# A graph network's second aggregation: gathered rows of y and a sort by source, or messages made on TensorE and added to DRAM by accumulating indirect DMAs

### Which function is being tuned?

```python
edge_index = stack([src, dst])
# L0: agg[dst] += h[src], linear layers, two batch norms
x = layernorm(x + L0(x, edge_index, ...))
# L1, the one that is changed: rows are src, columns are dst
support = x @ W                                        # called y below
gathered = support[dst] * edge_weight[:, None]
x = layernorm(x + segment_sum(gathered, src, N) + b)
# L2: three GCN layers, agg[dst] += (g * norm)[src]
x = layernorm(x + L2(x, edge_index, ...))
# L3: agg[dst] += relu(x[src] + edge_attr), then a feed-forward part
x = layernorm(x + L3(x, edge_index, edge_attr, ...))
```

### Which lines change?

The sort by src, the records, their scatter and read-back, the tables of stage 1, the store of y and the gather of its rows are gone. y stays in SBUF (in H), and the edges stay in the order of dst, so that each pair of a block and a tile needs 128 rows of y that lie in SBUF.

- Stage 0's tables now hold src and the weight of each edge of a pair too. During stage 0 VectorE finds, for every edge, whether an earlier edge of its block has the same src: if not, its target is row src, else a spare row (NP + its own number in the block).
- For each pair, TensorE spreads src over the partitions (ones times diagonal), VectorE compares it with src (times the weight), TensorE multiplies the one-hot of dst with that, ScalarE copies the product, TensorE multiplies it with the tile of y, and ScalarE copies the result to SBUF: row f is the sum of the messages of all edges of the pair whose src is that of edge f.
- GpSimd adds the 128 rows to one of two sums in DRAM with an accumulating indirect DMA, the pairs taking the two sums in turn; a DMA waits until the one before it on the same sum has landed.
- The sums are filled with zeros beforehand, and at the end read back tile by tile and added to X.

```diff
@@ -48,9 +48,9 @@
 
     assert WORDS == 2 * BATCH and SLOTS * W < 1 << 16 and B < 1 << 16 and SLOTS & (SLOTS - 1) == BANKS & (BANKS - 1) == 0
 
-    rec_dram = nc.dram_tensor("records_by_src", (B * P, REC), F32).ap()
+    sums = [nc.dram_tensor(f"sums_by_src{j}", (NP + P, D), F32).ap() for j in range(SUMS)]
     rec_u_dram = nc.dram_tensor("records_put_in_order", (KT * P * P, REC_U), I32).ap()
-    table = {k: nc.dram_tensor(f"table_{k}", (NP, D), F32).ap() for k in ("y", "g0", "g1", "g2", "x3")}
+    table = {k: nc.dram_tensor(f"table_{k}", (NP, D), F32).ap() for k in ("g0", "g1", "g2", "x3")}
     table["x"] = a["x"]
 
     with ExitStack() as ctx:
...
@@ -101,29 +101,29 @@
         bn_s = sb("bn_s", [P, 5, DH])
         unsorted = sb("unsorted", [1, 1], I32)
         dcol = sb("dcol", [P, 1])
-        cols = {k: sb(f"cols_{k}", [P, 6]) for k in ("dst", "src")}
+        cols = {"dst": sb("cols_dst", [P, 6])}
         cols_i = sb("cols_i", [P, 2], I32)
 
 
-        E1 = sb("E1", [P, max(2 * PAIRS + B, B * (REC + 1), EAS * D + B)])
-        rec_e = E1[:, 0:B * REC].rearrange("p (b w) -> p b w", w=REC)
-        slot_i = E1[:, B * REC:B * (REC + 1)].bitcast(I32)
-        idx["src"] = E1[:, 0:B].bitcast(I32)
-        dl["src"] = E1[:, B:B + PAIRS]
-        pair_w = E1[:, B + PAIRS:B + 2 * PAIRS]
+        E1 = sb("E1", [P, max(3 * PAIRS + PAIRS // 2, EAS * D + B)])
+        src_q, w_q = E1[:, 0:PAIRS], E1[:, PAIRS:2 * PAIRS]
+        to_q = E1[:, 2 * PAIRS:3 * PAIRS].bitcast(I32)
+        y_at = E1[0:1, 3 * PAIRS:3 * PAIRS + PAIRS // 2].bitcast(U16)
         EA = E1[:, 0:EAS * D].rearrange("p (s d) -> p s d", d=D)
         wnat3 = E1[:, 6 * D:10 * D].rearrange("p (q h d) -> p q h d", q=2, h=DH)
         eid = E1[:, EAS * D:EAS * D + B].bitcast(I32)
-        idx_ap = {"dst": idx["dst"][:, :], "src": idx["src"]}
-        dl_ap = {"dst": dl["dst"][:, :], "src": dl["src"]}
+        idx_ap = {"dst": idx["dst"][:, :]}
...
@@ -168,8 +153,17 @@
 
         aT0 = [tmp(0), tmp(1)]
         dg = [tmp(2)[:, 0:P], tmp(2)[:, P:2 * P]]
-        y_stage = [tmp(2), tmp(3), tmp(4), tmp(5)]
         c_bc = [tmp(3)[:, 0:P], tmp(3)[:, P:2 * P], tmp(4)[:, 0:P], tmp(4)[:, P:2 * P]]
+
+        zero = tmp(6)
+        assert NTMP >= 7
+
+
+        diag, eqw, cT = (ring[:, i * 2 * BATCH * P:(i + 1) * 2 * BATCH * P].rearrange("p (s j) -> p s j", j=P) for i in range(3))
+        rows_at = 3 * 2 * BATCH * P
+        rows = ring[:, rows_at:rows_at + 4 * BATCH * D].rearrange("p (s d) -> p s d", d=D)
+        part = ring[:, 0:4 * SUMS * D].rearrange("p (s d) -> p s d", d=SUMS * D)
+        assert rows_at + 4 * BATCH * D <= T * D
 
         def buf4(i):
             return [ring[:, (4 * i + j) * D:(4 * i + j + 1) * D] for j in range(4)]
@@ -189,10 +183,15 @@
 
         def landing(n, k):
 
+            n -= n > 1
             size = lambda kk: min(BATCH, B - kk * BATCH)
             g = k % GROUPS
             each = sum(size(kk) for kk in range(g, GB, GROUPS))
             return sm(f"gathered{g}"), 16 * (n * each + sum(size(kk) for kk in range(g, k + 1, GROUPS)))
+
+        def before_stage(n):
+
+            return n - (n > 1)
 
         def written(name):
             return sm(f"written_{name}"), 16 * T
...
@@ -283,19 +282,9 @@
             sp.wait_ge(sm("conv_weights"), 1)
             weights("c", "L1_gnn_W")
             row(bias[:, 1, :], "L1_gnn_b", sm("b_in"))
-            for t in range(T):
-                sp.wait_ge(sm("y_rows"), t + 1)
-                sp.dma_start(table["y"][t * P:(t + 1) * P, :], y_stage[t % 4]).then_inc(sm(f"y_out{t % 4}"), 16)
-
-            for i in range(4):
-                sp.wait_ge(sm(f"scattered{i}"), 16 * sum(b // 4 % 4 == i for b in range(B)))
-            sp.wait_ge(sm("z_product"), T)
-            full = (KT - 1) * P * P
-            load(rec_n[:, 0:KT - 1, :, :].rearrange("p j e w -> p j (e w)"),
-                 rec_dram[0:full, :].rearrange("(j p e) w -> p j (e w)", p=P, e=P), sm("rec_in"))
-            load(rec_n[0:KLAST, KT - 1, :, :].rearrange("p e w -> p (e w)"),
-                 rec_dram[full:B * P, :].rearrange("(p e) w -> p (e w)", e=P), sm("rec_in"))
-            relay(1)
+            for j in range(SUMS):
+                sp.dma_start(sums[j][0:NP, :].rearrange("(t p) d -> p t d", p=P),
+                             zero.unsqueeze(1).to_broadcast((P, T, D))).then_inc(sm("sums_in0"), 16)
 
             sp.wait_ge(sm("y_product"), T)
             weights("a", "L2_gnn_W1")
@@ -305,6 +294,13 @@
             sp.wait_ge(sm("z_shifted"), T)
             for i in range(3):
                 row(bias[:, i, :], f"L2_gnn_b{i + 1}", sm("b_in"))
+            for j in range(SUMS):
+                sp.wait_ge(sm(f"added{j}"), 16 * (PAIRS // SUMS))
+            for t in range(T):
+                if t >= 4 and t % 2 == 0:
+                    sp.wait_ge(sm("sum_kept"), t - 2)
+                for j in range(SUMS):
+                    load(part[:, t % 4, j * D:(j + 1) * D], sums[j][t * P:(t + 1) * P, :], sm(f"sums_in{t // 2 % 2}"))
             store_table("g0", lambda t: tile(H, t), sm("ln1_own"))
             relay(2)
             store_table("g1", lambda t: tile(H, t), sm("gcn_rows"))
...
@@ -442,21 +438,19 @@
             pool.wait_ge(sm("edges_ready"), 1)
             gather(0)
 
-            pool.wait_ge(sm("records_ready"), 1)
-            for b in range(B):
-                if b >= 16 and b % 4 == 0:
-                    pool.wait_ge(sm(f"scattered{b // 4 % 4}"), 64 * (b // 16))
-                pool.indirect_dma_start(
-                    out=rec_dram[:, :], out_offset=bass.IndirectOffsetOnAxis(ap=slot_i[:, b:b + 1], axis=0),
-                    in_=rec_e[:, b, :], in_offset=None).then_inc(sm(f"scattered{b // 4 % 4}"), 16)
-
-            pool.wait_ge(sm("seed_rows"), T)
-            link(gp.iota(scr["src"]["b"], [[1, PAIRS]], 0, channel_multiplier=0, allow_small_or_imprecise_dtypes=True))
-            pool.sem_inc(sm("constants"), 1)
-            for i in range(4):
-                pool.wait_ge(sm(f"y_out{i}"), 16 * len(range(i, T, 4)))
-            pool.wait_ge(sm("idx_ready"), 2)
-            gather(1)
+
+            pool.wait_ge(sm("rows_known"), 2)
+            pool.wait_ge(sm("sums_in0"), 16 * SUMS)
+            for k in range(QB):
+                pool.wait_ge(sm("rows_out"), k + 1)
+                for j in range(BATCH):
+                    q = k * BATCH + j
+                    if q >= SUMS:
+                        pool.wait_ge(sm(f"added{q % SUMS}"), 16 * (q // SUMS))
+                    pool.indirect_dma_start(
+                        out=sums[q % SUMS][:, :], out_offset=bass.IndirectOffsetOnAxis(ap=to_q[:, q:q + 1], axis=0),
+                        in_=rows[:, q % (4 * BATCH), :], in_offset=None, compute_op=ALU.add).then_inc(sm(f"added{q % SUMS}"), 16)
+
             for n, name in ((2, "g0"), (3, "g1"), (4, "g2")):
                 pool.wait_ge(*written(name))
...
@@ -585,26 +579,22 @@
             tile_starts(0, "dst")
             tile_pairs(0, "dst")
             pe.wait_ge(sm("idx_ready"), 1)
-            pair_tables(0, "dst", [dstf])
+            pe.wait_ge(sm("src_kept"), 1)
+            pair_tables(0, "dst", [dstf, srcf, w_n])
             pe.wait_ge(sm("tables_done"), 1)
             arm(0)
 
-            def sort_by_src(q):
-                if q == 56:
-                    tile_starts(1, "src")
-                if q == 59:
-                    tile_pairs(1, "src")
-                if q == 164:
-                    pe.wait_ge(sm("slots_known"), 1)
-                    turn_edges(slot_f, (4, 5)).then_inc(sm("rec_turned"), 1)
-                    turn_edges(dstf, (6, 7)).then_inc(sm("rec_turned"), 1)
-                if q == 170:
-                    pe.wait_ge(sm("rec_kept"), 1)
-                    turn_edges(srcf, (4, 5)).then_inc(sm("rec_turned"), 1)
-                    pe.wait_ge(sm("rec_kept"), 2)
-                    turn_edges(w_n, (6, 7)).then_inc(sm("rec_turned"), 1)
-
-            sum_pairs(0, sort_by_src)
+            def rows_of_pairs(q):
+                if q == 160:
+                    pe.wait_ge(sm("rows_known"), 1)
+                    for i in range(2):
+                        for j in range(KT):
+                            n = P if j < KT - 1 else KLAST
+                            last = pe.matmul(bank[4 + i][:, 0:HALF], first[0:n, j * P:(j + 1) * P],
+                                             sel[0:n, j, i * HALF:(i + 1) * HALF], start=(j == 0), stop=(j == KT - 1))
+                    last.then_inc(sm("rows_mm"), 1)
+
+            sum_pairs(0, rows_of_pairs)
 
 
...
@@ -696,14 +686,36 @@
             pe.wait_ge(sm("y_rows"), T)
 
 
-            pe.wait_ge(sm("turnable"), 2)
-            turn_edges(dst_f, (4, 5)).then_inc(sm("idx_turned"), 1)
-            pe.wait_ge(sm("idx_ready"), 2)
-            pair_tables(1, "src", [src_f, w_f])
-            pe.wait_ge(sm("tables_done"), 2)
-            arm(1)
-            sum_pairs(1)
```

(231 more changed lines are left out.)

### What does the profiler show before the change?

How to read it: one execution, slowest core, us unless ns; L and a number is a source line. 1 busy time by engine, 2 the same in 40 slices (tenths; PEclk the granted TensorE clock), 3 DMA queues, 4 the chain that set the end, 5 groups by cost and what they waited for, 6 DMA issues and landing times.

```text
span 7530.7 us, 57337 instructions
## 1 busy us (share of the span) xinstructions
PE 4222.5 (56%) x14394; PEld 3046.8 (40%) x14394; DVE 2102.3 (28%) x4042; ACT 478.7 (6%) x1352; POOL 5459.7 (72%) x5587
## 2 busy tenths in 40 slices
PE   4655659800055555455566655557555566655557
PEld 3433439700034444343444434445443444433346
DVE  6344312500022222321111211113111115444445
ACT  0000002200000000000000100002000001000002
POOL 6777777777777777577776577774777774777774
PEclk9766679955587777677778887778777777677778
DMA  3333340100033333333333333333333334666661
GB/s 96 102 89 89 95 126 5 36 1 1 1 94 104 104 104 104 116 105 105 105 105 100 109 105 105 105 105 110 105 105 105 105 105 135 194 192 195 195 195 56
DMA packets 423725, 774.25 MB, mean 103 GB/s; under 512 B 121790, under 2 KB 273268, under 8 KB 423412
## 3 DMA queue, kind: packets, MB, share of 16 engines
q0 software_dynamic: 250240, 616.54, 29.3%
q1 hardware_dynamic: 173172, 154.00, 6.5%
HBM read 730.40 MB, written 39.71 MB: 102 GB/s over the span
## 4 chain that ended last, share of the span: by engine, by line
POOL 68%; issue 22%; PE 5%; DVE 3%; DMA 2%; SPq 0%; ACT 0%; DVEq 0%; POOLq 0%; ACTq 0%
POOL ring L432 58%; POOL records_by_src L449 10%; PE acc L500 2%; DMA ring<-table_x,idx_dst 2%; PE acc L576 1%; DVE H L937 1%; DVE X L1071 1%; DVE ring L1052 1%; PE acc L495 1%; PE bank L486 1%; DVE onehot L1042 0%; DVE ring L1053 0%; DVE stats L1068 0%; PE bank L537 0%; DVE H L1275 0%
## 5 line engine op out<-in xcount | busy, mean ns | idle before, releaser
L576 PE MATMUL acc<-ring,onehot 128*128 x9984 | 3542.2, 517 | 2527.3 <-DVE onehot L1042 2113.6
L576 PEld LDWEIGHTS acc<-ring,onehot 128*128 128x128 f32 x9984 | 2452.0, 257 | 3613.6 <-issue 3169.0
L432 POOL DMA_INDIRECT ring<-table_g,idx_dst x2346 | 2231.1, 951 | 895.5 <-issue 713.7
L1042 DVE TENSOR_TENSOR onehot<-iota_row,dl_dst 128x512 f32<-128x512 f32 x1040 | 719.6, 692 | 3129.3 <-SPq L235 2923.6
L432 POOL DMA_INDIRECT ring<-table_x,idx_dst x782 | 821.5, 1051 | 328.4 <-issue 316.8
L432 POOL DMA_INDIRECT ring<-in_x_dram,idx_dst x782 | 828.7, 1060 | 260.8 <-issue 253.2
L432 POOL DMA_INDIRECT ring<-table_y,E x782 | 748.5, 957 | 250.9 <-issue 237.9
L449 POOL DMA_INDIRECT records_by_src<-E x782 | 753.4, 963 | 238.5 <-issue 238.5
L1039 DVE TENSOR_SCALAR onehot<-iota_row,E 128x128 f32<-128x128 f32 x832 | 232.8, 362 | 717.0 <-PE acc L576 393.7
L1052 DVE TENSOR_TENSOR ring<-ring,E 128x1024 f32<-128x1024 f32 x196 | 239.8, 1223 | 543.8 <-DMA ring<-table_x,idx_dst 543.7
L548 PE MATMUL bank<-ident,E 128*128 128x128 f32 (+1 forms) x7 | 1.7, 405 | 593.4 <-ACT E L863 593.4
(11 more groups left out here) (271 smaller groups left out, 2209.1 us busy)
## 6 DMA issues: line engine op xcount, KB each, us to landing
E<-in_edge_attr_dram SPq DMA_DIRECT2D x781, 128.0 KB, 3.1
ring<-table_g,idx_dst POOLq DMA_INDIRECT x2346, 2.8
table_g<-H SPq DMA_DIRECT2D x147, 128.0 KB, 1.7
ring<-in_x_dram,idx_dst POOLq DMA_INDIRECT x782, 2.8
records_by_src<-E POOLq DMA_INDIRECT x782, 2.1
ring<-table_y,E POOLq DMA_INDIRECT x782, 2.8
ring<-table_x,idx_dst POOLq DMA_INDIRECT x782, 3.5
table_y<-ring SPq DMA_DIRECT2D x49, 128.0 KB, 2.4
```

What stands on the lines that cost most here:

```text
L432: pool.indirect_dma_start(out=ring_v[:, b % SLOTS, 0:D], out_offset=None, in_=table[name][:, :], in_offset=bass.IndirectOffsetOnAxis(ap=id ...
L576: pe.matmul(acc4[:, ds(to, width)], onehot[:, (q * BATCH + j) % ONEHOTS, :], ring[:, ds(slot, width)], start=False, stop=True, skip_group_ ...
L1042: last = tt(onehot[:, s:s + BATCH, :], iota_row[:, :].unsqueeze(1).to_broadcast((P, BATCH, P)), dl_ap[which][:, q * BATCH:(q + 1) * BATCH] ...
```

### How long did it take before?

| | us |
|---|---|
| median of 3 runs | 7534.26 (7530.43 to 7542.79) |
| the profiled execution | 7532.52 |
| its span, first to last instruction | 7530.7 |
| GpSimd busy | 5459.7 (72%) |
| TensorE matmuls busy | 4222.5 (56%) |
| VectorE busy | 2102.3 (28%) |
| ScalarE busy | 478.7 (6%) |

### What was expected?

Scatter latency, two scatters per landing, was taken to bound the new path: 1456 + 10 + 13 + 80 = 1559 us against 1603 us, saving 44 us. Predicted: 7490 us, range 7220 to 7950.

### Faster or slower?

New time over old: 1.0399, so slower.

The changed kernel takes 7831.38 us (median of 8 runs, 7828.36 to 7834.91), the kernel before 7530.63 us beside it (7523.26 to 7542.79): a ratio of 1.0399, 95% interval 1.0388 to 1.041. It is 4.0% slower. The profiled execution has a span of 7824.3 us, against 7530.7 us.

A forecast was written before the change was run, and what follows sets the result against it.

The forecast's parts named there:

- What goes: From y's end to the statistics' end: record wait, tables, 782 gathers and 16 us of statistics, 1603 us, are taken away.
- The scatters: New path after y: 832 accumulating scatters, one in flight per sum, at 1.75 us each, 1456 us in all.
- How the landing was put together: Accumulating scatter's latency: a gather's 2.8 us plus 0.7 us for the second read, 3.5 us in all.
- The issue: GpSimd's scatter issues: 5.1 us for four; were they the limit, at 1.28 us each, the kernel would take 7100 us.
- The read-back: End of the new path: reading 12.8 MB of sums adds 80 us.
- The extra table matmuls: Ahead of stage 0: 28 more table matmuls add 13 us.
- The engines that make the messages: Batch of four pairs: VectorE 3.3 us and TensorE 3.3 us for about 2048 columns, so they can feed the scatters.
- the fill: Start of the new path: filling the pipeline adds 10 us.
- the other side: Scatters: accumulation lands after 4.2 us, 2.1 us each, 1747 us in all, kernel 7780 us; chance of slower 0.47.

### Why was the prediction wrong?

**The main cause.** The kernel got 4.0% slower because an accumulating indirect DMA is dear twice. What set the pace is its landing: it lands 3.8 us after its start, and each of the two sums in DRAM may have only one in flight, so 832 of them took 1799 us, 2.16 us each. The next limit is its issue, which holds GpSimd for 1.54 us. With the additions replaced by plain writes of the same rows, and nothing else altered, landing and issue fell to 2.4 and 0.96 us and the kernel took 7282 us instead of 7831 us, 3.5% less than the kernel before (7543 us beside it); that kernel leaves the additions out. What the change took away was real and could not pay for it.

**The sum, term by term.** The forecast was 1559 us for the new path against 1603 us for the old, from the end of y to the end of the statistics, 44 us less. Measured, by the ends of the statistics, the kernel is 294 us later there, so the forecast missed by 338 us.

- What goes: the wait of 593 us for the records and the 782 gathers with their tables, 1603 us in all. This was right: the first scatter starts at 1489.3 us, while y was complete at 1503 us before and the records then took 593 us more. It starts 11.6 us after y is complete, where 10 us were forecast to fill the pipeline.
- The scatters: forecast 1.75 us each, 1456 us in all; measured 2.16 us, 1799 us. This is the step that failed, by 343 us. Two scatters were given 3.5 us from one start to the next on the same sum; it is 4.33 us. Of the 0.83 us missing, about 0.5 us is the restart: once the landing is seen, the next scatter starts 0.27 us later, or 0.73 us later where the wait for the rows stands ahead of the wait for the sum. The forecast had no term for it. About 0.3 us is the landing, 3.8 us instead of 3.5. Over 416 such steps these are some 210 and 125 us. When GpSimd waited for the message rows once for two batches of four, and so half of the double waits went, the kernel went from 7831 to 7784 us, near the 48 us that 104 times 0.46 us give.
- How the landing was put together: 3.5 us was a gather's 2.8 us and 0.7 us for a second read. That it came near to 3.8 us was in part luck. A plain write of these rows lands after 2.4 us and the accumulation puts 1.4 us on top, so the base was 0.4 us too high and the extra 0.7 us too low.
- The issue: it was put at 1.28 us, the gather's, and a kernel limited by it at 7100 us. It is 1.54 us and 0.30 us behind it. With four sums instead of two, where almost nothing waits for a landing, a scatter still takes 1.85 us, and the kernel 7650 us against 7543 us of the one before.
- The read-back: forecast 80 us on top, from no row; measured 108 us, with the 16 us of the old statistics inside it. It missed by 28 us.
- The extra table matmuls: 28 more were put at 13 us. The trace of the kernel before has 28 records in 12.7 us for the 14 matmuls that make one table, since a float32 matmul is two records, so 28 more are 56 records and about 25 us. The first gather that had to wait for a free slot does start 22.7 us later, at 131.2 us instead of 108.6 us. But GpSimd's gather issues in this stage took 47.1 us less, so stage 0 ended 24.5 us earlier, not 13 us later, and y was complete 25 us earlier. This gain no term foresaw. The slow issues among them stand beside long instructions of VectorE from SBUF to SBUF in both kernels, and they became shorter when the sort went; that these instructions cause them was not tried by itself.
- The engines that make the messages: forecast 3.3 us of VectorE and 3.3 us of TensorE for four, below the 5.1 us of four issues at the gather's price. That they could feed the scatters held: with plain writes and four sums four scatters took 5.1 us, with the messages made as in the changed kernel. TensorE's figure was misread all the same. Eight records of 3.29 us are four products of 256 columns, 1024 columns and not 2048, so at the pace of that row four messages need 6.6 us, more than the 5.1 us. Measured, TensorE was busy for 5.1 us for four in the changed kernel (mean granted clock 0.81) and for 3.8 us with plain writes and four sums (0.99); VectorE took 3.4 to 3.5 us. The step came out right, but not for the reason given.

The terms add up: 343 us for the scatters, 4 us for the last landing, 28 us for the read-back and 2 us for the fill, less 38 us for y that came 25 us earlier instead of 13 us later, are 339 us, against the 338 us missed.

**What stood as the other side.** A landing of 4.2 us with 2.1 us for each scatter and 7780 us in all was named as the way to be slower. The landing alone is 3.8 us, but with the restart the step is 4.33 us, and this is what happened. The chances of 0.50 and 0.47 said that it was nearly as likely; the time lies inside the range, the direction was wrong.

**How far from break-even.** For the statistics to end at 3105.6 us as before, with the read-back of 108 us and the last landing of 3.7 us, the 831 steps had (3105.6 - 1489.3 - 108 - 3.7) / 831 = 1.81 us each. The issue alone gives 1.85 us. So by this sum no number of sums brings this form to break-even, and more sums add read-back: four sums shortened the scatters by 263 us and lengthened the read-back by 73 us.

**Beside the Trainium skill.** The Trainium skill, page "DMA: Bandwidth & Descriptors", section "Anatomy of one DMA — SWDGE (gpsimd) path", fits a DMA issued by GpSimd as 2.0 us plus its bytes at 436 GB/s, which would be an estimate of 2.3 us for 128 KB. The plain write's 2.4 us agrees with that; the gather's 2.8 us lies 0.5 us above it and the accumulation's 3.8 us 1.5 us above it. The section "Rules for kernel authors" of the same page says that an accumulation reads its destination and writes it later with nothing held in between, so that one should wait for the earlier DMA's semaphore. Each kernel here keeps that wait; what happens without it no run here shows.

### What carries over to other kernels?

Before replacing a gather by accumulating scatters, cost a scatter by the larger of its issue with the gap behind it and of (landing + restart) / number of independent destinations: here 1.84 us and (3.8 + 0.5) / 2 = 2.15 us, against 1.28 us for a gather. Measured were 2.16 us, and 1.85 us with four destinations; for plain writes to two it gives (2.4 + 0.5) / 2 = 1.45 us where 1.52 us were measured. In a chain that goes from landing to landing, the time from a landing to the next start is a term of its own and is paid every time; keep only one wait ahead of the instruction that restarts it. If the work that is taken away was paced by an engine's queue, ask first what the same queue pays for each instruction that takes its place. And when a record's time is used as a price, count first how many records one operation of the program has: here a float32 matmul has two, and both prices of TensorE in this forecast were half of what their rows give.

### What did the runs show of the hardware?

- An accumulating indirect DMA of 128 rows of 1 KB in float32 costs GpSimd 1.54 us to issue and lands after 3.8 us; a plain one to the same rows 0.96 us and 2.4 us. The landing hardly depends on how many may be in flight: its median was 3.8 us with one, two and four sums.
- A wait that GpSimd carries out as an instruction of its own ahead of an indirect DMA makes it start 0.73 us after the landing instead of 0.27 us.
- Indirect gathers whose issue takes 0.95 us were seen to take 1.75 us beside a scan of 128x896 on VectorE and 1.79 us beside a tensor-tensor instruction of 128x882; the cause was not tried.
- With the same messages made, TensorE's mean granted clock between 1600 and 2400 us was 0.81 at 2.16 us for each scatter and 0.99 at 1.27 us.
